# Ternary weights made inside the first half's pipeline, two or three row tiles a step, with the difference of the two comparisons on GpSimd

### Which function is being tuned?

```python
def _ternary_dequant(w):                       # w: 1024 x 1024, groups of 128 columns of a row
    wg = w.reshape(O, I // GROUP_SIZE, GROUP_SIZE)
    scale = jnp.clip(jnp.mean(jnp.abs(wg), axis=-1, keepdims=True), EPS)
    wn = wg / scale
    q = jnp.where(wn > 0.5, 1.0, jnp.where(wn < -0.5, -1.0, 0.0))
    return (q * scale).reshape(O, I)

def attn(x, w_q, w_k, w_v, w_o):               # 16 heads of 64, causal; each product with a ternary weight
    q, k, v = (split_heads(x @ _ternary_dequant(w).T) for w in (w_q, w_k, w_v))
    q, k = _apply_rope(q, cos, sin), _apply_rope(k, cos, sin)
    probs = softmax(causal(q @ k.T * 64 ** -0.5))
    return merge_heads(probs @ v) @ _ternary_dequant(w_o).T

x = x + attn(_layernorm(x), w_q, w_k, w_v, w_o)
x = x + cross_attention(_layernorm(x), ctx_2048, ctx_2048)
x = x + top1_experts(_layernorm(x), A, B, Wr, br)
```

### Which lines change?

The stage `weights` is gone. `self_attention` makes the same 32 row tiles from lists (`made`): eight tiles before its first step, three tiles in each of the steps 0 to 3, two in each of the steps 4 to 9. The output weight comes last (steps 6 to 9), with one buffer for `sign` and one for `rows` where there were two. The first two of sequence 0's value projections stay at steps 0 and 1, the other two move from steps 2 and 3 to 4 and 5. VectorE writes both comparisons as whole-tile operations, and GpSimd subtracts one from the other, where VectorE had eight operations that compared and subtracted at once.

```diff
-        with ExitStack() as st1:
-            wT = [st1.enter_context(nc.sbuf_tensor(f"wT{m}", [P, 2, DT, D], F16))
-                  for m in range(4)]
-            early = [st1.enter_context(nc.sbuf_tensor(name, shape, F32)) for name, shape in
-                     (("xin", [P, D]), ("xres", [P, 2, BANK]), ("cos", [P, T]), ("sin", [P, T]))]
-            x_0 = x[0].rearrange("(n p) (k i) -> n p k i", p=P, k=2)
-            weights(nc, consts, wT, (w_q, w_k, w_v, w_o), early,
-                    (x[0, 0:P], x_0[1], rope_cos, rope_sin))
-            self_attention(nc, consts, banks, wT, early, x, scratch, queries)
+        self_attention(nc, consts, banks, (w_q, w_k, w_v, w_o), rope_cos, rope_sin, x, scratch,
+                       queries)
         second_half(nc, consts, banks, A, B, Wr, br, scratch, queries, ctx, out)
-def weights(nc, consts, wT, mats, early, early_from):
...
-                dve.tensor_tensor(below[:, p, :].rearrange("p (g i) -> p g i", g=NG), w,
-                                  thr[:, u, 1, :].unsqueeze(2).broadcast_to([P, NG, GROUP]),
-                                  ALU.is_lt).then_inc(compared, 1)
-                dve.wait_ge(compared, n + 1)
-                if n > 1:
-                    dve.wait_ge(halved, 2 * (n - 2) + 2)
-                for g in range(NG):
-                    cols = bass.ts(g, GROUP)
-                    last = dve.scalar_tensor_tensor(sign[:, p, cols], stage[:, u, cols],
-                                                    thr[:, u, 0, g:g + 1], below[:, p, cols],
-                                                    ALU.is_gt, ALU.subtract)
-                last.then_inc(signs, 1)
...
+    def staging(name, slots, pairs):
+        with ExitStack() as tmp:
+            return [tmp.enter_context(nc.sbuf_tensor(f"{n}_{name}", shape, dt)) for n, shape, dt in
+                    (("stage", [P, slots, D], F32), ("below", [P, D], F16),
+                     ("sign", [P, pairs, D], F16), ("rows", [P, pairs, 2, D], F16))]
+    first_set = staging("qkv", NS, 2)
+    woT = sb("wT3", [P, 2, DT, D], F16)
+    last_set = staging("o", 2, 1)
+    yT = sb("yT", [P, 2, DT, T], F16)
+    q2T = sb("q2T", [P, 2 * DT, P], F16)
+    xres = sb("xres", [P, 2, BANK])
+    wT = (wqT, wkT, wvT, woT)
...
-        extra[g + 2], extra[g + 3] = ("v", b, 1), ("v", b, 3)
+        at = g + 2 if b > 0 else 4
+        extra[at], extra[at + 1] = ("v", b, 1), ("v", b, 3)
...
+    made = {-1: [(2, 0), (2, 1), (2, 2), (2, 3), (0, 0), (1, 0), (0, 1), (1, 1)]}
+    for g in range(NPAIR - 2):
+        made[g] = [(0, g + 2), (1, g + 2)] + ([(2, 4 + g)] if g < 4 else [])
+    for g in range(4):
+        made[NPAIR - 2 + g] = [(3, 2 * g), (3, 2 * g + 1)]
+    tiles = [c for g in sorted(made) for c in made[g]]
+    number = {c: n for n, c in enumerate(tiles)}
+    NQKV = 3 * DT
+    def tiles_at(g, k):
+        return [number[c] for c in made[g][k:k + 1]] if g in made else []
+    def staged(n):
+        if n < NQKV:
+            stage, below, sign, rows = first_set
+            return stage[:, n % NS], below[:], sign[:, n % 2], rows[:, n % 2]
+        stage, below, sign, rows = last_set
+        return stage[:, n % 2], below[:], sign[:, 0], rows[:, 0]
...
+            def load_weights(n):
+                m, t = tiles[n]
+                if NS <= n < NQKV:
+                    sp.wait_ge(signs, n - NS + 1)
+                if n >= NQKV + 2:
+                    sp.wait_ge(signs, n - 1)
+                sp.dma_start(staged(n)[0], mats[m][t * P:t * P + P]) \
+                    .then_inc(weights_loaded(n)[0], 16)
+            def transpose_weights(n):
+                m, t = tiles[n]
+                if n == NQKV:
+                    for k in (1, 2):
+                        sp.wait_ge(*weights_transposed(NQKV - k))
+                sp.wait_ge(halved, 2 * n + 2)
+                sp.dma_start_transpose(
+                    wT[m][:, :, :, bass.ts(t, P)].rearrange("p i a o -> p (i a) o"),
+                    staged(n)[3].rearrange("p i d -> p (i d)")) \
+                    .then_inc(weights_transposed(n)[0], 16)
+                after = n + NS if n < NQKV else n + 2
+                if n < NQKV - NS or NQKV <= n < 4 * DT - 2:
+                    load_weights(after)
...
+            for m in range(NT):
+                sp.dma_start(tile(("x", m)), x_t[m]).then_inc(x_first[m], 16)
+                load_weights(m)
+            for n in range(NT, NS):
+                load_weights(n)
+            for to, source in ((cos, rope_cos), (sin, rope_sin)):
+                sp.dma_start(to[:], source).then_inc(tables_in, 16)
+            for n in range(NQKV, NQKV + 2):
+                load_weights(n)
+            for n in range(len(made[-1])):
+                if n < NT:
+                    transpose_tile(splits[n])
+                if n == NT:
+                    load_x(x_load[-1])
+                transpose_weights(n)
             for g in range(GEND):
...
                     swap(g)
+                for n in tiles_at(g, 0):
+                    transpose_weights(n)
                 if 0 <= g - SCORES < GP:
                     transpose_probabilities(g - SCORES)
+                for n in tiles_at(g, 1) + tiles_at(g, 2):
+                    transpose_weights(n)
...
+                if b == 0:
+                    for m in range(2):
+                        pe.wait_ge(*weights_transposed(number[m, s]))
...
+                if b == 0 and j < 2:
+                    for t in range(4):
+                        pe.wait_ge(*weights_transposed(number[2, 4 * j + t]))
...
+            def scaled_rows(n):
+                sign, rows = staged(n)[2:]
+                act.wait_ge(signs, n + 1)
+                act.wait_ge(low_done, n + 1)
+                if 1 < n < NQKV:
+                    act.wait_ge(*weights_transposed(n - 2))
+                if n > NQKV:
+                    act.wait_ge(*weights_transposed(n - 1))
+                for i, scale in ((0, scaleW), (1, low)):
+                    for g in range(NG):
+                        cols = bass.ts(g, GROUP)
+                        last = act.activation(rows[:, i, cols], sign[:, cols], ACT.Copy,
+                                              scale=scale[:, n % NS, g:g + 1])
+                    last.then_inc(halved, 1)
...
+            for n in range(len(made[-1])):
+                if n < NT:
+                    high_tile(splits[n])
+                scaled_rows(n)
             for g in range(GEND):
                 if g - 1 in extra and extra[g - 1][0] == "v":
                     high_values(extra[g - 1])
...
                     high_y(g - SUMS - 1)
                 if g < GP:
                     projection(g)
+                for n in tiles_at(g, 0):
+                    scaled_rows(n)
                 if 0 <= g - SCORES < GP:
                     probabilities(g - SCORES)
+                for n in tiles_at(g, 1):
+                    scaled_rows(n)
                 if g in split_at:
                     high_tile(split_at[g])
+                for n in tiles_at(g, 2):
...
+            def signed(n):
+                below, sign = staged(n)[1:3]
+                pool.wait_ge(compared, 2 * n + 2)
+                pool.tensor_tensor(sign, sign, below, ALU.subtract).then_inc(signs, 1)
...
+            reciprocal_root(norms[0])
+            for n in range(len(made[-1])):
+                signed(n)
+                if n < NT:
+                    low_tile(norms[n])
+                if n < NT - 1:
+                    reciprocal_root(norms[n + 1])
+                if n == 2 * NT:
+                    reciprocal_root(norms[NT])
+            pool.wait_ge(tables_in, 32)
             for g in range(GEND):
                 if 0 <= g - SCORES < GP:
                     sines(g - SCORES)
+                for n in tiles_at(g, 0):
+                    signed(n)
                 if 0 <= g - SUMS - 1 < GP:
                     low_y(g - SUMS - 1)
                 if g in stats_at:
                     reciprocal_root(stats_at[g])
+                for n in tiles_at(g, 1):
+                    signed(n)
                 if 0 <= g - SCORES < GP:
                     low_probabilities(g - SCORES)
                 if g in split_at:
                     low_tile(split_at[g])
+                for n in tiles_at(g, 2):
+                    signed(n)
...
+            def ternary(n):
+                stage, below, sign, _ = staged(n)
+                u = n % NS
+                w = stage.rearrange("p (g i) -> p g i", g=NG)
+                dve.wait_ge(*weights_loaded(n))
+                dve.tensor_reduce(asum[:, u, :], w, AX.X, ALU.add,
+                                  apply_absolute_value=True).then_inc(summed, 1)
+                dve.wait_ge(summed, n + 1)
+                if n >= NS:
+                    dve.wait_ge(halved, 2 * (n - NS) + 2)
+                for to, factor, bound in ((scaleW, W_SCALE, ALU.max), (high, W_SCALE, ALU.max),
```

(132 more changed lines are left out.)

### What did one profiled run look like?

One profiled execution on the slowest core, in us unless ns is written; L12 is line 12 of the kernel. 1 busy time (PEld: TensorE's weight loads), 2 busy tenths in 40 slices (PEclk: granted clock), 3 DMA queues, 4 the chain that ended last, 5 costly groups with the idle time before them and its releaser, 6 DMA issues. The chain is left out here.

```text
span 2470.5 us, 52778 instructions
## 1 busy us (share of the span) xinstructions
PE 2128.1 (86%) x19912; PEld 1389.7 (56%) x19912; DVE 1502.9 (61%) x4625; ACT 1173.5 (48%) x2690; POOL 1101.6 (45%) x1112
## 2 busy tenths in 40 slices
PE   0008899999999999999999999996359999998998
PEld 0005666666666666666666666663245555555554
DVE  9973555556556556555655565553357777777764
ACT  8972333333333333333333333331366777777771
POOL 0002444444444444444444444432256565666661
PEclk9999999999999999999999999997669999999999
DMA  8863356466466466465465565544587787868662
GB/s 209 206 151 80 79 125 144 120 148 142 117 153 139 118 152 138 120 150 136 124 151 130 131 150 125 128 122 113 163 192 172 171 200 167 211 160 209 164 152 71
DMA packets 742270, 360.30 MB, mean 146 GB/s; under 512 B 687992, under 2 KB 688248, under 8 KB 742016
## 3 DMA queue, kind: packets, MB, share of 16 engines
q1 hardware_dynamic: 742016, 356.91, 61.0%
HBM read 105.16 MB, written 50.33 MB: 63 GB/s over the span
## 5 line engine op out<-in xcount | busy, mean ns | idle before, releaser
L62 PE MATMUL ps_j<-xT,wT 128*128 128x256 f16 x3696 | 418.5, 274 | 196.2 <-DMA xT<-xh 196.2
L62 PEld LDWEIGHTS ps_j<-xT,wT 128*128 128x128 f16 x3696 | 362.6, 98 | 254.8 <-issue 196.2
L650 POOL TENSOR_TENSOR halves<-prob,halves 128x384 f16<-128x384 f32 x256 | 238.0, 930 | 541.0 <-ACT halves L608 540.9
L87 DVE CUSTOM_DVE_ANT_0 prob<-ps_s,mask 128x128 f32<-128x128 f32 (+1 forms) x1024 | 304.7, 353 | 160.3 <-PE ps_s L77 153.7
L93 ACT ACTIVATE prob<-prob,negmax 128x128 f32<-128x128 f32 x512 | 201.5, 394 | 265.7 <-DVE negmax L87 265.6
L729 DVE TENSOR_TENSOR raw<-raw,cos 128x512 f32<-128x512 f32 x128 | 135.6, 1059 | 301.6 <-DMA swp<-raw 301.6
L733 DVE TENSOR_TENSOR raw<-raw,swp 128x512 f32<-128x512 f32 x128 | 142.8, 1116 | 237.5 <-POOL swp L637 237.5
L62 PE MATMUL ps_t<-xT,wT 128*128 128x256 f16 x2448 | 275.6, 273 | 0.0
L62 PEld LDWEIGHTS ps_t<-xT,wT 128*128 128x128 f16 x2448 | 239.5, 98 | 38.4
L94 ACT ACTIVATE prob<-prob,negmax 128x256 f32<-128x256 f32 x512 | 252.6, 493 | 0.0
L1161 POOL TENSOR_TENSOR halves<-prob,halves 128x384 f16<-128x384 f32 x256 | 231.3, 915 | 47.3 <-ACT halves L1106 46.9
(11 more groups left out here) (137 smaller groups left out, 3571.1 us busy)
## 6 DMA issues: line engine op xcount, KB each, us to landing
swp<-raw SPq DMA_DIRECT2D x512, 64.0 KB, 2.0
xin<-in_x SPq DMA_DIRECT2D x33, 512.0 KB, 4.0
queries<-q2T SPq DMA_DIRECT2D x32, 512.0 KB, 3.1
kv<-in_ctx SPq DMA_DIRECT2D x16, 1024.0 KB, 5.9
qT<-queries SPq DMA_DIRECT2D x16, 1024.0 KB, 7.3
x<-after_self_attention SPq DMA_DIRECT2D x16, 1024.0 KB, 5.5
out<-x SPq DMA_DIRECT2D x16, 1024.0 KB, 4.8
xres<-in_x SPq DMA_DIRECT2D x31, 512.0 KB, 3.9
```

What stands on the lines that cost most here:

```text
L62: last = pe.matmul(out, lhs(i, a), rhs(j, a), start=a == 0 and k == 0, stop=a == n_tiles - 1 and k == 2)
L87: dve.tensor_tensor_reduce(scores[:, cols], bank[:, cols], hidden, scale, NO_SCORE, ALU.add, ALU.min, least[:, n:n + 1]).then_inc(done, 1)
L650: pool.tensor_tensor(halves[:, e, 1, :], prob[:, e], halves[:, e, 0, :], ALU.subtract).then_inc(prob_lo, 1)
```

### What were the times without the change?

| | before |
|---|---|
| measured, median of three | 2474.3 us |
| profiled execution: time, span | 2472.29 us, 2470.5 us |
| busy in the span: PE, VectorE (DVE), ScalarE (ACT), GpSimd (POOL) | 86%, 61%, 48%, 45% |
| mean busy share of the 16 DMA engines | 61% |
| mean granted clock of TensorE | 0.973 of full speed |

### Faster or slower?

The edit saved 1.7% of the run time.

The changed kernel takes 2431.45 us, the median of four runs (2430.97 to 2435.5), against 2473.61 us for the kernel before in the same runs. The ratio is 0.9834, with a 95% interval of 0.9817 to 0.9851: 42 us faster. The forecast was 2419 us with a range of 2396 to 2442 us. The profiled execution has a span of 2429.2 us.

A forecast was written before the change was run, and what follows sets the result against it. ScalarE and VectorE bound the merged stretch at about 194 us; 15 us of start and losses of 20 and 25 us put the yT transpose near 254 us, 55 us earlier: 2474.3 to 2419 us, range 2396 to 2442 us.

The forecast's parts named there:

- the merge as the source of the gain: Weight making and the ten steps share one stretch; the first transpose into yT comes near 254 us instead of 309.
- ScalarE's share: ScalarE's busy time in the merged stretch before the first transpose into yT: 156.3 + 37.2 = 193.5 us.
- VectorE's share: VectorE before that transpose: 165.2 + 54.4, less 70.1 fused, plus 39.0 whole-tile comparisons, gives 188.5 us.
- far below: GpSimd in the merged stretch: gains 32 subtractions of about 2.3 us, 74 us, and does not bound.
- 25 us for all ordering losses together: Merged stretch: fixed orders across five queues, VectorE slowed beside GpSimd, swaps queued behind weight transposes, perhaps 25 us.
- 15 us of start: Start of the merged stretch, until its first tile of signs is there: some 15 us, added to about 194 us.
- 45 us of losses: Added to the merged stretch's bound: 20 us for the output weight's single buffers, perhaps 25 us for orders, slowing and swaps.
- The output weight's single buffers: Output weight tiles: scaling waits for the previous transpose, comparison for scaling; 5 us for each of four steps, 20 us.
- The tail of losses: The two losses added to the merged stretch's 209 us, 20 us and perhaps 25 us, putting the transpose near 254 us.
- 209 us of bound: Merged stretch before the first transpose into yT: ScalarE and VectorE at about 194 us, plus some 15 us of start.
- The way to a slower kernel: Weight tiles and the pipeline's chain wait for each other in turn; about 2496 us; chance of slower 0.03.
- strongest rival: Taking turns, each of ten steps takes about 27 us, step 10 begins near 330 us; chance of slower 0.03.

### Why was the prediction right, and 12 us short?

The prediction said 55 us faster (2419 us), and it was 42 us (2431.45 us, ratio 0.9834, interval 0.9817 to 0.9851). The direction, the merge as the source of the gain and the range held; one term of the sum was too small.

**The main cause of the gain is the merge of the two stages.** The prediction merged two stretches, 196 us in which TensorE did nothing and the ten steps after them, and asked what the busiest engines need until the first transpose into `yT`. That transpose moved from 308.6 to 265.0 us, 43.6 us, while the rest of the kernel kept its length (2161.9 and 2164.2 us). About half of it is the overlap of weight tiles with steps: with the 24 query, key and value tiles all made ahead of the first step, where 16 of them stood beside steps 0 to 5, the transpose came 22.9 us later and the kernel took 2453.1 us (ratio 0.9920 to the kernel before). The other half is the border between the stages. In the kernel before 40.6 us lie between the end of the last tile's scaling and the first scores, with the preparation of `x` and TensorE's first projections in them; with the 24 tiles ahead it is 10.1 us, for 5.0 us more of work among the tiles, so 25.5 us. The prediction had this idle time inside its 196 us and did not name it. The size of this half is read from two traces; no run put the border back alone.

The output weight's tiles beside steps 6 to 9 gained nothing on the kernel before: they and their steps cost 4.8 us more than one after the other, and 22.9 + 25.5 - 4.8 = 43.6 us. With all 32 tiles ahead of the first step the kernel took 2481.0 us against 2475.3 us for the kernel before in the same runs; there the gain of the border is used up by output tiles that take 9.5 us each with single buffers, where they took 5.1 us with two. A query, key or value tile hardly got cheaper: their transposes follow each other at 4.9 us where it was 5.1 us.

**ScalarE's share was right.** 193.5 us were forecast before that transpose, and 193.9 us measured.

**VectorE's share was the step that failed.** The prediction took 70.1 us of fused comparisons off VectorE, put a second 39.0 us of whole-tile comparisons in, left GpSimd "far below", and came to 188.5 us. The trace has 223.9 us, 35 us more. The prediction did name VectorE slowed beside GpSimd, but only as a part of 25 us for all ordering losses together. Set against their durations in the kernel before, the scalings to `scaleW` took 12.2 us more (554 ns each in place of 170), the rotation's ten additions 12.5 us more (2263 ns in place of 1014), the `below` comparisons 4.0 us, thresholds 3.2 us, `low` 3.3 us and the casts 2.0 us, 37 us in all. Such an operation ends only when GpSimd's 2.1 us subtraction is over: a scaling that began inside one ended at 47.34 us, the subtraction at 47.32 us. With GpSimd's subtraction cut to 8 of 1024 columns these durations fell back (247 and 824 ns), VectorE was busy 195.7 us, and the kernel took 2414.4 us, 20 us less in the comparison of ratios (0.9751 against 0.9834). With the fused form put back on VectorE the kernel took 2435.1 us, ratio 0.9839: GpSimd's help and what it cost cancelled. Not all of the 20 us is due to the hold-ups: the cut also brings each tile's signs 2 us sooner, and ScalarE waited 5.0 us for signs in place of 25.8 us.

The error in the sum is larger than the error in the time. With the measured 223.9 us in place of 194 us, the same 15 us of start and 45 us of losses give 284 us, and the transpose came at 265.0 us. A part of the 45 us was meant for the slowing itself. The rest is waits and hold-ups that the sum adds and that overlapped: over VectorE's busy time and the 15 us the changed kernel lost 26 us, and with GpSimd's subtraction cut, where VectorE had less to do, 37 us. That the total came within 12 us is in part luck.

The Trainium skill, "SBUF — State Buffer", section "SBUF: two separate sides", says that VectorE and GpSimd share one pair of ports, which an operation holds for its whole length and which VectorE wants in its two-port modes or with two inputs from SBUF. By that rule the trace agrees: the addition of two SBUF tiles waits to GpSimd's end, and the reduction, with one input, keeps its 1.21 us beside it. The scaling has one input and waits too, which the rule asks for if it runs in a two-port mode; no run here shows its mode.

**The output weight's single buffers were priced about right.** The prediction gave them 20 us in steps 6 to 9. In 187 to 265 us VectorE was idle for 22.5 of 78 us, with 7.5 us before `sign_o`, which waits for the buffer, and 6.1 us before a tile not yet loaded, 13.6 us. How much of the other 9 us goes back to the buffers is not shown. Standing bare, with all tiles made ahead, the same eight tiles needed 9.5 us each (their transposes start at 142.7 to 208.9 us).

**The tail of losses.** Together, 209 us of bound and 45 us of losses put the transpose at 254 us; it came at 265.0 us. With GpSimd's subtraction cut it came at 247.9 us, 39 us over the same bound, so without the hold-ups the losses were near what was allowed. Swaps and rotations did wait behind weight work, but rarely: VectorE waited 8.1 us for GpSimd's sine products in the whole stretch.

**The way to a slower kernel did not happen.** The prediction's strongest rival was about 27 us for each of the ten steps, because weight tiles and the pipeline would take turns. From 57 us, where the eight first tiles are about done, to 265 us the ten steps took 21 us each. VectorE was busy 171.9 of those 208 us. The rival's price was itself too high: 2.4 tiles a step at the 5.1 us of the kernel before and steps of 11.2 us make 23.5 us, an estimate from the two traces. So the steps with tiles ran only some 3 us a step better than turns would have.

What stays open: which part of the 20 us belongs to hold-ups and which to the later signs; and with the subtraction cut, 52 us of VectorE's time before the transpose are still not busy. ScalarE had 193 of 248 us and the DMAs a mean share of 0.97 in 60 to 140 us, but which of them bounds that version was not tried.

### What carries over to other kernels?

When a serial first stage is folded into a pipeline, add up each engine's busy time over both stretches up to the first point that needs both: that bound was right here to 0.4 us for ScalarE, whose operations nothing held up. Look separately at the border between the two: here 40.6 us between the last weight work and the first scores became 10.1 us, about as much gain as the overlap itself. Work moved from VectorE to GpSimd is not free for VectorE. Count GpSimd's busy time too where VectorE's operations run beside it, above all those with two inputs from SBUF, and look in the profile for mean durations that grew, since such waits are booked as busy and no list of waits has them. Cutting the GpSimd operation into eight pieces shortened single hold-ups (the addition from 2263 to 741 ns), but took only 6.5 us off VectorE's busy time, cost GpSimd 70% more (123.0 against 72.4 us), and made the kernel slower (2445.5 us).

### What did the runs show of the hardware that was not expected?

- A hold-up goes both ways. GpSimd's subtraction takes 2.12 us when it starts beside a reduction, and 2.50 us when it starts inside VectorE's product `raw` x `cos`. VectorE's next addition then lasts until GpSimd is through (73.81 + 2.42 = 76.23 us).

```profile
73.02 0.68 DVE L804 TENSOR_TENSOR raw<-raw,cos 128x512 f32<-128x512 f32 x1
73.18 2.50 POOL L657 TENSOR_TENSOR sign_qkv<-sign_qkv,below_qkv 128x1024 f16<-128x1024 f16 x1 [2.65 <-DVE below_qkv L744]
73.81 2.42 DVE L808 TENSOR_TENSOR raw<-raw,swp 128x512 f32<-128x512 f32 x1
```

- The addition ends 0.55 us after the subtraction (75.68 us), less than its own 0.69 us: nearly all of it ran after GpSimd was done.
- TensorE's granted clock is 0.77 on average from 57 to 265 us of the changed kernel, where TensorE is busy 122.1 of 208 us, and 0.97 over the same ten steps of the kernel before (1.0 is 2.4 GHz, 0.5 is 1.2 GHz). It costs nothing that shows: VectorE waited 1.2 us for scores in the stretch.
